# Two-layer graph network on one Trainium2 core: the first layer's column sum of squares moves from VectorE to GpSimd

## The chip, the cores and the metric

The kernel runs on one core of one Trainium2 chip. A core has five engines with their own instruction queues: TensorE (PE in the profile, its weight loads PEld), VectorE (DVE), ScalarE (ACT), GpSimd (POOL) and SyncE (SP). They meet through semaphores. The metric is the device time of one execution in microseconds; lower is better.

## The reference, cut to what matters

Two layers work on 50,000 nodes with 256 features and 25,000 edges. The first layer makes a filter for each edge, multiplies it with the source node's row, sums the messages per target node, sends the sums through a small network and normalises each column over all nodes; so it needs, for every column, the sum of h and the sum of its squares.

```python
filt = silu(rbf @ Wf1 + bf1) @ Wf2 + bf2
msg = x[col] * filt
agg = segment_sum(msg, row, num_segments=N)
h = silu(agg @ Wu1 + bu1) @ Wu2 + bu2
mean = h.mean(0); var = square(h - mean).mean(0)
x1 = layernorm(x + x + gamma * (h - mean) * rsqrt(var + 1e-5) + beta)
```

The second layer takes a segment maximum over edges of a linear map of source and target rows, adds it and normalises each row again. The change doesn't touch it.

## The kernel before, in words

Edges are first sorted by their target node: counted, ranked and scattered into a table in memory, together with their filter rows. Then comes the first layer, over 49 tiles of 512 sorted edges (four groups of 128 in the partitions, 256 features each); then the column normalisation; then a pass over all 50,000 nodes; then the second layer over the same 49 tiles.

Every engine has its own software pipeline, written with a helper that takes (lag, stage) pairs: in step c a stage with lag k works on tile c - k, in the order of the list, and the middle steps stand in a hardware loop of four steps. In the first layer:

- SyncE loads a tile's sorted rows and their following keys (`load_edges`).
- GpSimd (`gather0`, L521) waits for the tile's row numbers from VectorE (`ends`) and issues four indirect gathers of 128 node rows each (L504) into one of two buffers of `gathered`.
- VectorE has, in each step, `ends` (L1142, tile c: row numbers to integers), `message_rows` (L1194, tile c - 1: gathered rows times filter rows), `sum_messages` (L1206, tile c - 2: two segmented scans from PSUM), `d_and_stats` (tile c - 4) and `tails` (L1150 to L1157, tile c: four tiny instructions that find each row's last edge).
- TensorE transposes the "goes on" flags (L714, after `tails`), runs the first product (L725), transposes messages (L747) and runs the second product (L736).
- ScalarE applies the nonlinearity (L898), squares (L906), issues the store of the rows (L912) and copies the transposed flags (L890).

`d_and_stats` is the place of the change. It adds a bias row to the product (L1177, two instructions, from PSUM to `d_rows`), adds the rows that are a node's last edge to the accumulator `acc_d` (L1185, four instructions of 128x256, all operands in SBUF), waits for the four squares that ScalarE writes to `sq`, and adds these to `acc_q` in one 128x1024 instruction (L1188):

```python
dve.wait_ge(L["sq"], 4 * (t.n + 1))
dve.tensor_tensor(acc_q[:, :, :], acc_q[:, :, :], sq[:, s, :, :], ALU.add).then_inc(L["stats"], 1)
```

The semaphore `stats` counts tiles done. ScalarE's `squares` waits for it before it writes over a buffer of `sq` (there are two); TensorE waits for all 49 before it sums both accumulators over the partitions (L758), and GpSimd before it turns to the node pass (L536 and L541). VectorE runs in order, so the wait for the squares also kept `tails` of a later tile from writing over the `is_last` flags that ScalarE's squares still read.

Of the kernel before, what the change touches and what calls it, by code (L numbers as in the profile page):

```python
# [25 lines left out]
ALU = mybir.AluOpType  # L26
# [3 lines left out]
SUB = 4  # L30
# [22 lines left out]
def pipeline(eng, count, unroll, stages):  # L53

    lags = max(lag for lag, _ in stages)

    def step(c, k=None):  # L60
        for lag, body in stages:
            if k is not None or 0 <= c - lag < count:
                body(Tile(c - lag, unroll, k))

    first = lags + max(unroll, 2)
    rounds = (count - 1 - first) // unroll
    for c in range(first):
        step(c)
    with eng.Fori(0, rounds) as k:
        for j in range(unroll):  # L70
            step(first + j, k)
    for c in range(first + rounds * unroll, count + lags):
        step(c)


def wait(eng, sem, value, most=None):

    if isinstance(value, int):
        if most is not None:
            value = min(value, most)  # L80
        if value <= 0:
            return
    eng.wait_ge(sem, value)


def build(nc, x, src, dst, attr, wf1, bf1, wf2, bf2, wu1, bu1, wu2, bu2, gamma, beta,
# [4 lines left out]
    NT = -(-E // TE)  # L91
# [23 lines left out]
    with ctx:  # L115
        def sb(name, shape, dt=F32):
            return ctx.enter_context(nc.sbuf_tensor(name, shape, dt))
# [4 lines left out]
        def sem(name):  # L122
            return ctx.enter_context(nc.semaphore(name))
# [60 lines left out]
        msg = msg_hot[:, :].rearrange("p (c e) -> p c e", c=KC)  # L184
# [5 lines left out]
        acc_d, acc_q = (acc_earlier[:, i * SUB * D:(i + 1) * SUB * D].rearrange("p (g d) -> p g d", g=SUB)  # L190
                        for i in range(2))
# [22 lines left out]
        same_row = sb("same_row", [P, 2, TE + 1])  # L214
# [13 lines left out]
        agg, zt = (layer_all[:, 2 * i * KC * TE:2 * (i + 1) * KC * TE].rearrange("p (s c e) -> p s c e", s=2, c=KC)  # L228
                   for i in range(2))
        d_rows, sq = (layer_all[:, 2 * i * KC * TE:2 * (i + 1) * KC * TE].rearrange("p (s g d) -> p s g d", s=2, g=SUB)  # L230
                      for i in range(2, 4))
# [11 lines left out]
        stats = sb("stats", [P, SLOTS, R, 6])  # L243
# [39 lines left out]
        def layer_sems(a, names):  # L283
            return {k: sem(f"{k}{a}") for k in names} | {
                "edges_in": [sem(f"edges_in{a}_{i}") for i in range(4)],
                "gathered": [sem(f"gathered{a}_{i}") for i in range(2)],
                "stored": [sem(f"rows_stored{a}_{i}") for i in range(2)]}

        l0 = layer_sems(0, ("same_bank", "same_row", "msg", "msg_bank", "agg", "z_bank", "z", "h_bank", "d", "sq", "stats",
                            "tails", "tail_step", "ends"))  # L290
        l1 = layer_sems(1, ("same_bank", "same_row", "xt_bank", "xt", "xt2_bank", "xt2", "e_bank", "e",
                            "best", "best_bank", "sum", "stats", "moments", "spread", "sd", "inv", "neg", "rows",
# [46 lines left out]
        def _(sp):  # L339
# [27 lines left out]
            for k, (_, j) in enumerate(PAIRS):  # L367
                sp.dma_start(wf1_s[k * G:(k + 1) * G, :], filt_parts[0:G, j, :]).then_inc(s_filt_w, 16)
# [48 lines left out]
        def _(pool):  # L417
# [108 lines left out]
                gather([ends_i[:, t.slot(4), 0, g:g + 1].bitcast(U32) for g in range(SUB)], x,  # L526
                       gathered[:, s], l0["gathered"][s])

            pipeline(pool, NT, 4, [(0, gather0)])

            def gather_nodes(t, rows=P, r=R):
                s = t.slot(SLOTS)
# [10 lines left out]
                        in_offset=bass.IndirectOffsetOnAxis(ap=node_i[0:rows, s, 0, j:j + 1].bitcast(U32), axis=0),  # L543
                        bounds_check=EP - 1, oob_is_err=False).then_inc(nd_gathered[s], 16)

            pool.wait_ge(l0["stats"], NT)
            for i in range(2):
                pool.wait_ge(l0["stored"][i], 16 * ((NT + 1 - i) // 2))
            pipeline(pool, NN + 1, SLOTS, [(0, node_stage(gather_nodes))])
# [38 lines left out]
        def _(pe):  # L588
# [117 lines left out]
            L = l0  # L706
# [44 lines left out]
            pipeline(pe, NT, 4, [(1, same_rows(L, same_bank0)), (3, update_in), (1, messages), (3, update_out)])  # L751


            pe.wait_ge(L["stats"], NT)
            pe.wait_ge(s_order, 3)
            for j, acc in enumerate((acc_d, acc_q)):
                for g in range(SUB):
# [77 lines left out]
        def _(act):  # L835
# [44 lines left out]
            L = l0  # L880
# [18 lines left out]

            def squares(t):  # L900
                s = t.slot(2)
                wait(act, L["stats"], t.n - 1)
                for g in range(SUB):
                    if g % 2 == 0:
                        act.wait_ge(L["d"], 2 * t.n + g // 2 + 1)
                    act.activation(sq[:, s, g, :], d_rows[:, s, g, :], ACT.Square,  # L906
                                   scale=is_last[:, t.slot(4), g:g + 1]).then_inc(L["sq"], 1)

            def store_rows(t):
# [3 lines left out]
                              d_rows[:, s, :, :]).then_inc(L["stored"][s], 16)  # L913

            pipeline(act, NT, 4, [(3, silu_z), (4, squares), (4, store_rows), (1, same_copy(L, same_bank0, L["agg"]))])

            act.wait_ge(s_vector, 7)
# [67 lines left out]
        def _(dve):  # L985
# [158 lines left out]

            def tails(t, L, key):
                q = t.slot(4)
                if L is l1:
                    wait(dve, L["stored"][t.slot(2)], 64 * (t.turn(2) - 1))
                dve.wait_ge(L["edges_in"][q], 32 * t.turn(4) + 32)
                dve.tensor_tensor(goes_on[:, q, :], edge[:, q, :, key], next_key[:, q, :], ALU.is_equal).then_inc(L["tail_step"], 1)  # L1150
                dve.wait_ge(L["tail_step"], 2 * t.n + 1)
                dve.scalar_tensor_tensor(out=tail_f[:, q, :], in0=goes_on[:, q, :], scalar=SKIP, in1=edge[:, q, :, key],
                                         op0=ALU.mult, op1=ALU.add).then_inc(L["tail_step"], 1)
                dve.wait_ge(L["tail_step"], 2 * t.n + 2)
                dve.scalar_tensor_tensor(out=is_last[:, q, :], in0=tail_f[:, q, :], scalar=N - 0.5, in1=ones[:, 0:SUB],
                                         op0=ALU.is_lt, op1=ALU.mult)
                dve.scalar_tensor_tensor(out=tail_i[:, q, :], in0=tail_f[:, q, :], scalar=1.0, in1=tail_f[:, q, :],  # L1157
                                         op0=ALU.mult, op1=ALU.max).then_inc(L["tails"], 1)

            L = l0  # L1160
# [10 lines left out]
            def d_and_stats(t):  # L1171
                s, q = t.slot(2), t.slot(4)
                wait(dve, L["stored"][s], 16 * t.turn(2))
                wait(dve, L["sq"], 4 * (t.n - 1))
                for j in range(2):
                    dve.wait_ge(L["h_bank"], 2 * t.n + j + 1)
                    dve.tensor_tensor(d_rows[:, s, 2 * j:2 * j + 2, :],  # L1177
                                      bank[2 + j][:, :].rearrange("p (g d) -> p g d", g=2),
                                      shift[:, :].rearrange("p (a d) -> p a d", a=1).to_broadcast([P, 2, D]),
                                      ALU.add).then_inc(L["d"], 1)  # L1180
                wait(dve, L["stats"], t.n)
                for g in range(SUB):
                    if g % 2 == 0:
                        dve.wait_ge(L["d"], 2 * t.n + g // 2 + 1)
                    dve.scalar_tensor_tensor(out=acc_d[:, g, :], in0=d_rows[:, s, g, :], scalar=is_last[:, q, g:g + 1],  # L1185
                                             in1=acc_d[:, g, :], op0=ALU.mult, op1=ALU.add)
                dve.wait_ge(L["sq"], 4 * (t.n + 1))
                dve.tensor_tensor(acc_q[:, :, :], acc_q[:, :, :], sq[:, s, :, :], ALU.add).then_inc(L["stats"], 1)  # L1188

            def message_rows(t):  # L1190
                s = t.slot(2)
# [5 lines left out]
            def sum_messages(t):  # L1197
# [5 lines left out]
                for c in range(KC):  # L1203
# [3 lines left out]
                                           ALU.add).then_inc(L["agg"], 1)  # L1207

            pipeline(dve, NT, 4, [(0, lambda t: ends(t, L, OTHER0, 1)), (1, message_rows), (2, sum_messages), (4, d_and_stats),
                                  (0, lambda t: tails(t, L, KEY0))])  # L1210

            def node_index(t, rows=P, r=R):
# [34 lines left out]
            for j in range(1, 3):  # L1247
                bn(dve.scalar_tensor_tensor(out=bn_tmp[:, :], in0=shift_parts[:, j, :], scalar=ident[:, j:j + 1],
                                            in1=bn_tmp[:, :], op0=ALU.mult, op1=ALU.add))
# [107 lines left out]
            def max_edges(t):  # L1357
# [5 lines left out]
                for o in range(KC):  # L1363
# [3 lines left out]
                                           ALU.max).then_inc(M["best"], 1)  # L1367

            pipeline(dve, NT, 4, [(0, lambda t: ends(t, M, OTHER1, 2)), (3, last_rows), (2, max_edges), (0, lambda t: tails(t, M, KEY1))])


# [25 lines left out]
```

## Time and profile before

| | |
|---|---|
| median of 3 runs | 2356.32 us (2354.67 to 2357.67) |
| profiled execution | 2355.09 us, span 2353.3 us |
| busy over the span | PE 1910.2 us (81%), DVE 1669.1 (71%), ACT 1013.0 (43%), POOL 1477.2 (63%) |
| first layer's loop | from about 536 to 986 us |
| `acc_q` adds on VectorE (L1188) | 49, from 570.7 to 985.1 us |
| first-layer gathers on GpSimd (L504) | 196, 1.03 us each |

The span is the time from the first to the last instruction of the profiled execution; its own time is 1.8 us more. Busy shares over the whole span mix stages with different limits, so the stage of the change has to be read by itself: by windows of time, by the chain of work that ended last, and by the timeline of one step.

### The profile page before, as it was taken

Reading aid. Unit: us, or ns where it says so; the run is one execution under the profiler, and the core shown is the slowest. Engines: PE = TensorE matmul, PEld = TensorE weight load, DVE = VectorE, ACT = ScalarE, POOL = GpSimd, SP = SyncE. Lnnn points to the kernel's source line nnn. Section 1 sums busy time; section 2 is a strip of 40 time slices with the busy share of each in tenths; the row PEclk is TensorE's granted clock in tenths of the full one; section 3 lists DMA queues with packets and bytes.
Section 4 is the critical chain, followed back from the end, with each engine's and each line's share of the span. In section 5 each row is a group of like instructions: output and inputs, shape, how many; then the busy total and the mean of one; then the engine's idle time right before and its main releaser. Section 6 shows DMA issues by size and latency. Waiting matters only on the chain.

```text
span 2353.3 us, 35305 instructions
## 1 busy us (share of the span) xinstructions
PE 1910.2 (81%) x8271; PEld 1203.0 (51%) x8271; DVE 1669.1 (71%) x5642; ACT 1013.0 (43%) x2163; POOL 1477.2 (63%) x1703
## 2 busy tenths in 40 slices
PE   3699999996999999777777777747877787787775
PEld 2488888874666666432333333315445544445542
DVE  5999999995999998777777777744444444444443
ACT  0033332222344444356767676654444444444442
POOL 2057777775444444376776767647777777777773
PEclk9999999997999999989999999978887888988887
DMA  2011111116666667269999999962333333333331
GB/s 51 31 54 63 68 67 62 63 71 180 174 181 188 178 178 227 78 219 310 311 317 320 312 316 315 307 201 81 79 85 90 93 96 97 97 98 98 99 99 48
DMA packets 242131, 353.21 MB, mean 150 GB/s; under 512 B 109307, under 2 KB 167475, under 8 KB 241962
## 3 DMA queue, kind: packets, MB, share of 16 engines
q0 software_dynamic: 65856, 141.45, 19.5%
q10 hardware_dynamic: 54004, 128.11, 14.8%
q1 hardware_dynamic: 122230, 83.20, 13.6%
q8 instruction: 15, 0.25, 0.0%
q14 instruction: 26, 0.21, 0.0%
HBM read 210.72 MB, written 180.54 MB: 166 GB/s over the span
## 4 chain that ended last, share of the span: by engine, by line
DVE 27%; issue 19%; DMA 18%; POOL 17%; PE 11%; ACT 3%; ACTq 1%; SPq 1%; DVEq 1%; POOLq 1%
POOL gathered_all L504 7%; DMA layer_all<-d_sorted,node_i 6%; DMA out_dram<-node_x_all 5%; DMA gathered_all<-in_x_dram,ends_i 4%; POOL out_dram L513 4%; POOL layer_all L541 3%; DVE msg_hot L1020 3%; POOL node_x_all L504 3%; DVE hot_lo L1025 3%; PE bank L812 3%; DVE picked L1105 3%; PE bank L814 3%; DVE pay_t L1120 2%; DVE layer_all L1206 2%; DMA node_x_all<-x_tab,ends_i 2%
## 5 line engine op out<-in xcount | busy, mean ns | idle before, releaser
L541 POOL DMA_INDIRECT layer_all<-d_sorted,node_i x392 | 391.2, 998 | 162.7 <-issue 112.8
L504 POOL DMA_INDIRECT gathered_all<-in_x_dram,ends_i x196 | 202.6, 1033 | 222.0 <-DVE ends_i L1142 170.0
L775 PE MATMUL bank<-layer_all,ident 128*128 128x512 f32 x392 | 213.1, 670 | 121.2 <-DVE layer_all L1281 121.2
L1366 DVE TENSOR_TENSOR_SCAN layer_all<-same_row,layer_all,bank 128x512 f32<-128x512 f32 x96 | 122.8, 1280 | 211.3 <-PE bank L814 211.3
L931 ACT ACTIVATE node_x_all<-bank,neg,inv 128x256 f32<-128x256 f32 x392 | 224.4, 573 | 94.5 <-DVE neg L1312 92.2
L496 POOL DMA_INDIRECT sorted<-pay_t,place_i x196 | 193.1, 985 | 88.8 <-issue 82.5
L513 POOL DMA_INDIRECT out_dram<-layer_all,tail_i x196 | 195.6, 998 | 78.9 <-issue 57.3
L504 POOL DMA_INDIRECT gathered_all<-x_tab,ends_i x196 | 188.5, 962 | 88.6 <-issue 59.4
L933 ACT ACTIVATE layer_all<-bank,neg,inv 128x256 f32<-128x256 f32 x392 | 225.7, 576 | 0.0
L504 POOL DMA_INDIRECT node_x_all<-x_tab,ends_i x196 | 185.2, 945 | 59.7 <-issue 58.2
L1281 DVE SCALAR_TENSOR_TENSOR layer_all<-layer_all,node_i,bank 128x256 f32<-128x256 f32 x392 | 161.9, 474 | 84.8 <-DMA layer_all<-d_sorted,node_i 84.5
L812 PE MATMUL bank<-h_xt,w_dst 128*128 128x512 f32 x392 | 216.0, 634 | 0.0
L771 PE MATMUL bank<-node_x_all,ident 128*128 128x512 f32 x392 | 206.8, 610 | 0.0
L814 PE MATMUL bank<-h_xt,w_src 128*128 128x512 f32 x392 | 201.3, 595 | 0.0
L775 PEld LDWEIGHTS bank<-layer_all,ident 128*128 128x128 f32 x392 | 72.5, 201 | 248.7 <-DVE layer_all L1281 187.7
L736 PE MATMUL bank<-wu_s,layer_all 128*128 128x256 f32 x784 | 181.4, 384 | 2.1 <-ACT layer_all L898 1.6
L647 PE MATMUL bank<-wf_s,h_xt 128*128 128x256 f32 x784 | 180.4, 383 | 2.1 <-issue 1.3
L725 PE MATMUL bank<-layer_all,wu_s 128*128 128x512 f32 x392 | 180.2, 603 | 0.0
L898 ACT ACTIVATE layer_all<-bank,cols 128x512 f32<-128x512 f32 x98 | 67.4, 687 | 241.3 <-PE bank L725 241.3
L736 PEld LDWEIGHTS bank<-wu_s,layer_all 128*128 128x128 f32 x784 | 145.0, 190 | 30.2 <-ACT layer_all L898 5.2
L979 ACT ACTIVATE layer_all<-layer_all,cols 128x512 f32<-128x512 f32 x98 | 70.7, 721 | 204.6 <-DVE layer_all L1366 204.6
L647 PEld LDWEIGHTS bank<-wf_s,h_xt 128*128 128x128 f32 x784 | 145.1, 190 | 21.4 <-issue 2.6
(186 smaller groups left out, 3961.9 us busy)
## 6 DMA issues: line engine op xcount, KB each, us to landing
node_x_all<-in_x_dram SPq DMA_DIRECT2D x97, 512.0 KB, 5.6
x_tab<-layer_all ACTq DMA_DIRECT2D x97, 512.0 KB, 3.6
out_dram<-node_x_all ACTq DMA_DIRECT2D x97, 512.0 KB, 5.2
edge<-sorted SPq DMA_DIRECT2D x49, 520.0 KB, 4.2
d_sorted<-layer_all ACTq DMA_DIRECT2D x49, 512.0 KB, 3.1
layer_all<-d_sorted,node_i POOLq DMA_INDIRECT x392
sorted<-pay_t,place_i POOLq DMA_INDIRECT x196, 2.5
gathered_all<-in_x_dram,ends_i POOLq DMA_INDIRECT x196
```

Of the source, the lines that this page charges most:

```text
L496: pool.indirect_dma_start(out=table, out_offset=bass.IndirectOffsetOnAxis(ap=place_i[:, s, g:g + 1].bitcast(U32), axis=0), in_=pay_t[:, s, ...
L504: pool.indirect_dma_start(out=to[:, g, :], out_offset=None, in_=table, in_offset=bass.IndirectOffsetOnAxis(ap=idx[g], axis=0)).then_inc(do ...
L513: pool.indirect_dma_start(out=out, out_offset=bass.IndirectOffsetOnAxis(ap=tail_i[:, t.slot(4), g:g + 1].bitcast(U32), axis=0), in_=sq[:, ...
L541: pool.indirect_dma_start(out=node_d[0:rows, s, j, :], out_offset=None, in_=d_sorted, in_offset=bass.IndirectOffsetOnAxis(ap=node_i[0:rows ...
L647: mm = pe.matmul(filt_bank[j][:, (g % 2) * D:(g % 2 + 1) * D], h1[:, t.slot(2), c, g * P:(g + 1) * P], wf2_s[:, c, :], start=(c == 0), sto ...
L736: mm = pe.matmul(bank[2 + j][:, (g % 2) * D:(g % 2 + 1) * D], zt[:, s, c, g * P:(g + 1) * P], wu2_s[:, c, :], start=(c == 0), stop=(c == K ...
L771: pe.matmul(z[i], ident2[0:rows, 0:rows], node_x[0:rows, s, 2 * i:2 * i + 2, :].rearrange("p a d -> p (a d)"), start=False, stop=False)
L775: pe.matmul(z[i], ident[0:rows, 0:rows], node_d[0:rows, s, 2 * i:2 * i + 2, :].rearrange("p a d -> p (a d)"), start=False, stop=True).then ...
L812: pe.matmul(bank[5 + o][:, :], w_dst[:, c, o * P:(o + 1) * P], xt2[:, s, c, :], start=(c == 0), stop=False)
L814: mm = pe.matmul(bank[5 + o][:, :], w_src[:, c, o * P:(o + 1) * P], xt[:, s, c, :], start=False, stop=(c == KC - 1))
L931: act.activation(node_x[0:rows, s, j, :], z(j, rows), ACT.Identity, scale=inv[0:rows, s, 1, j:j + 1], bias=neg[0:rows, s, 1, j:j + 1])
L933: mm = act.activation(node_d[0:rows, s, j, :], z(j, rows), ACT.Identity, scale=inv[0:rows, s, 0, j:j + 1], bias=neg[0:rows, s, 0, j:j + 1])
```

## The change

VectorE no longer adds `sq` to `acc_q`. GpSimd gets a second stage with lag 4 behind `gather0`: it waits for the four squares of the tile and for its own previous add, and adds `sq` to `acc_q` itself. A new semaphore `stats_q` counts these adds; `stats` now counts the 196 instructions of `acc_d`. Those that waited for `stats` wait for both. Two waits replace what VectorE's order gave: `tails` on VectorE waits for the squares of four tiles before, and `squares` on ScalarE waits for `tails` of its own tile.

```diff
-            pipeline(pool, NT, 4, [(0, gather0)])
+            def sum_squares(t):
+                pool.wait_ge(l0["sq"], 4 * (t.n + 1))
+                wait(pool, l0["stats_q"], t.n)
+                pool.nop(nofuse=True)
+                pool.tensor_tensor(acc_q[:, :, :], acc_q[:, :, :], sq[:, t.slot(2), :, :], ALU.add).then_inc(l0["stats_q"], 1)
+
+            pipeline(pool, NT, 4, [(0, gather0), (4, sum_squares)])
...
-            pool.wait_ge(l0["stats"], NT)
+            pool.wait_ge(l0["stats"], SUB * NT)
+            pool.wait_ge(l0["stats_q"], NT)
...
-            pe.wait_ge(L["stats"], NT)
+            pe.wait_ge(L["stats"], SUB * NT)
+            pe.wait_ge(L["stats_q"], NT)
...
             def squares(t):
                 s = t.slot(2)
-                wait(act, L["stats"], t.n - 1)
+                wait(act, L["stats_q"], t.n - 1)
+                act.wait_ge(L["tails"], t.n + 1)
...
             def tails(t, L, key):
                 q = t.slot(4)
+                if L is l0:
+                    wait(dve, L["sq"], 4 * (t.n - 3))
...
-                wait(dve, L["stats"], t.n)
+                wait(dve, L["stats"], 4 * t.n)
                 for g in range(SUB):
...
                     dve.scalar_tensor_tensor(out=acc_d[:, g, :], in0=d_rows[:, s, g, :], scalar=is_last[:, q, g:g + 1],
-                                             in1=acc_d[:, g, :], op0=ALU.mult, op1=ALU.add)
-                dve.wait_ge(L["sq"], 4 * (t.n + 1))
-                dve.tensor_tensor(acc_q[:, :, :], acc_q[:, :, :], sq[:, s, :, :], ALU.add).then_inc(L["stats"], 1)
+                                             in1=acc_d[:, g, :], op0=ALU.mult, op1=ALU.add).then_inc(L["stats"], 1)
```

## Rows read from the trace of the kernel before

**Rows 1.** Source view of one line: count, ns min/median/max, first and last start.

```profile
L1188 DVE TENSOR_TENSOR acc_earlier<-acc_earlier,layer_all x49: 1207/1218/1226, 570.7 to 985.1; 128x1024 f32<-128x1024 f32 x49
```

**Rows 2.** Windows: stretch, its length, busy us (count) of PE, PEld, DVE, ACT, POOL; clock.

```profile
830.00:890.00 60.00, 59.33 (x253) 38.55 (x252) 55.01 (x105) 25.31 (x56) 28.28 (x29) 1.00 0.64 182
```

**Rows 3.** Chain that ended last, first layer: start, us, what.

```profile
690.72 4.03 DMA gathered_all<-in_x_dram,ends_i
...
725.22 4.14 DMA gathered_all<-in_x_dram,ends_i
```

**Rows 4.** Timeline of one step, 702 to 713 us: start, us, engine, line.

```profile
702.23 0.15 DVE L1150 TENSOR_TENSOR goes_on<-edge,next_key 128x4 bf16<-128x4 f32 x1
...
703.23 0.17 DVE L1142 SCALAR_TENSOR_TENSOR ends_i<-edge 128x4 int32<-128x4 f32 x1 [0.38 <-issue]
703.45 1.23 DVE L1194 TENSOR_TENSOR gathered_all<-gathered_all,edge 128x1024 f32<-128x1024 f32 x1
...
704.16 1.32 POOL L504 DMA_INDIRECT gathered_all<-in_x_dram,ends_i  x1 [4.68 <-DVE ends_i L1142]
...
708.13 1.66 DVE L1185 SCALAR_TENSOR_TENSOR acc_earlier<-layer_all,is_last,acc_earlier 128x256 f32<-128x256 f32 x4
708.29 1.13 POOL L504 DMA_INDIRECT gathered_all<-in_x_dram,ends_i  x1 [0.30 <-issue]
...
708.47 0.90 ACT L906 ACTIVATE layer_all<-layer_all,is_last 128x256 f32<-128x256 f32 x2
...
709.71 1.22 DVE L1188 TENSOR_TENSOR acc_earlier<-acc_earlier,layer_all 128x1024 f32<-128x1024 f32 x1
710.85 0.15 DVE L1150 TENSOR_TENSOR goes_on<-edge,next_key 128x4 bf16<-128x4 f32 x1
...
711.39 0.15 DVE L1142 SCALAR_TENSOR_TENSOR ends_i<-edge 128x4 int32<-128x4 f32 x1
...
712.37 1.23 DVE L1194 TENSOR_TENSOR gathered_all<-gathered_all,edge 128x1024 f32<-128x1024 f32 x1 [0.82 <-DMA gathered_all<-in_x_dram,ends_i]
```

**Rows 5.** Timeline of VectorE, a step without a gather wait or loop branch.

```profile
650.61 0.15 DVE L1150 TENSOR_TENSOR goes_on<-edge,next_key 128x4 bf16<-128x4 f32 x1
...
658.67 0.15 DVE L1150 TENSOR_TENSOR goes_on<-edge,next_key 128x4 bf16<-128x4 f32 x1
```

**Rows 6.** Groups of GpSimd by form: busy us, mean ns | idle before.

```profile
L483 POOL TENSOR_TENSOR attr_left<-attr_left,attr_c 128x80 f32<-128x80 f32 x98 | 36.3, 371 | 14.8 <-POOL attr_c L475 0.7
...
L475 POOL CAST attr_c<-attr_left 128x160 bf16<-128x160 f32 x49 | 17.6, 359 | 6.5
...
L450 POOL TENSOR_TENSOR theta_phi<-theta_phi 128x512 f32<-128x512 f32 x1 | 1.3, 1267 | 4.7 <-DMA rows_b<-in_L_gnn_bf_dram 4.7
```

**Rows 7.** Source view of L1020, 28 to 42 us: count, ns min/median/max.

```profile
L1020 DVE TENSOR_SCALAR msg_hot<-iota_b,parts x20: 253/266/1277, 29.3 to 40.6; 128x196 bf16<-128x196 bf16 x20
```

**Rows 8.** Timelines of VectorE and GpSimd at 35 us, near the start.

```profile
35.51 2.56 DVE L1020 TENSOR_SCALAR msg_hot<-iota_b,parts 128x196 bf16<-128x196 bf16 x4
35.63 1.27 POOL L450 TENSOR_TENSOR theta_phi<-theta_phi 128x512 f32<-128x512 f32 x1 [4.71 <-DMA rows_b<-in_L_gnn_bf_dram]
```

**Rows 9.** Timeline of VectorE and GpSimd at 114 us.

```profile
114.41 1.34 DVE L1040 TENSOR_TENSOR_SCAN incl<-ones,cnt_s 128x256 f32<-128x256 f32 x2
114.66 0.55 POOL L475 CAST attr_c<-attr_left 128x160 bf16<-128x160 f32 x1
```

**Rows 10.** Timelines at 124 us: GpSimd's cast, then VectorE.

```profile
124.26 0.46 POOL L475 CAST attr_c<-attr_left 128x240 bf16<-128x240 f32 x1
...
124.39 0.46 DVE L1078 SCALAR_TENSOR_TENSOR acc_earlier<-high_row,parts,before_b 128x128 bf16<-128x128 bf16 x1
```

**Rows 11.** Source view of L1078, 300 to 330 us.

```profile
L1078 DVE SCALAR_TENSOR_TENSOR acc_earlier<-high_row,parts,before_b x13: 337/338/339, 299.9 to 324.1; 128x128 bf16<-128x128 bf16 x13
```

**Rows 12.** Timeline at the first layer's end.

```profile
985.14 1.22 DVE L1188 TENSOR_TENSOR acc_earlier<-acc_earlier,layer_all 128x1024 f32<-128x1024 f32 x1
...
986.71 0.95 POOL L536 MEMSET layer_all<- 128x1024 f32 x1 [31.66 <-DMA d_sorted<-layer_all]
```

More of the change, by code:

```diff
@@ L287, in layer_sems @@
                 "stored": [sem(f"rows_stored{a}_{i}") for i in range(2)]}
-        l0 = layer_sems(0, ("same_bank", "same_row", "msg", "msg_bank", "agg", "z_bank", "z", "h_bank", "d", "sq", "stats",
+        l0 = layer_sems(0, ("same_bank", "same_row", "msg", "msg_bank", "agg", "z_bank", "z", "h_bank", "d", "sq", "stats", "stats_q",
                             "tails", "tail_step", "ends"))
```

## The prediction

> **What bounds the kernel now.** The change touches one stage, the first layer's loop over 49 tiles, so I read that stage alone, in four views.
>
> The source view of the add that is removed gives the pace: 49 adds from 570.7 to 985.1 us, that is 414.4 us over 48 steps, 8.63 us a step [rows 1]. The windows inside the loop show two engines near full: of 60 us PE is busy 59.33 and DVE 55.01, at a granted clock of 1.00 (2.4 GHz), while POOL is busy 28.28 [rows 2]. So DVE's saving can't be taken further than PE allows: by this window PE needs 59.33/60 x 8.63 = 8.53 us a step.
>
> The chain of waits says which loop sets the pace. It passes through a landing gather in every second step: 690.72, once between, and 725.22, 34.50 us for four tiles, again 8.63 each [rows 3]. The timeline shows why. `ends` at 703.23 lets POOL issue its gathers from 704.16, the last until 709.42; the rows have landed when `message_rows` starts at 712.37, after an idle 0.82 us: 9.14 us from `ends` to `message_rows`, and 8.21 from POOL's first gather [rows 4]. DVE waits for that in about every second step. The other steps run at DVE's own pace: 8.06 us between two `goes_on` [rows 5], and 8.62 (702.23 to 710.85) where the loop of four steps branches [rows 4]. DVE alone, without gather waits, needs (3 x 8.06 + 8.62)/4 = 8.20 us a step.
>
> Last, the order of work about the removed add [rows 4]: the four `acc_d` instructions run from 708.13 to 709.79, ScalarE's last square ends at 709.37, POOL's last gather at 709.42, the old add starts at 709.71, and the tiny instructions of `tails` follow it from 710.85, then `ends` at 711.39. So POOL's new add becomes possible just as DVE turns from `acc_d` to `tails`. That coincidence decides the case.
>
> **The change part by part.**
>
> *Removed from DVE:* the add holds the queue from 709.71 to 710.85, 1.14 us [rows 4]. DVE's own step falls from 8.20 to 7.06.
>
> *Added to POOL:* one 128x1024 f32 add a tile, with both inputs in SBUF. The trace has no such instruction there; the nearest are the same operation at 128x512, 1.267 us, and at 128x80, 0.371 [rows 6]. The slope is (1267 - 371)/432 = 2.07 ns an element, so 1.267 + 512 x 2.07 = 2.33 us; doubling the 512 row gives 2.53, a bound from above, and the line 2.3 one from below. I take 2.37, a little over the line, since the 80-element mean holds some lengthened ones. The Trainium skill, GPSIMD Engine Reference, § 3.1, has 4497 ns for such an add of 2048 elements; half of it, an estimate of 2.25 us, would take some 5 us off the sum below. No row here shows that size.
>
> *What the add does to DVE:* POOL's and DVE's instructions are not independent in this trace. Of twenty L1020 on DVE the median takes 0.266 us and one takes 1.277 [rows 7]; the group of four that starts at 35.51 is the stretched one (2.56 us), and POOL's 1.27 us add starts in it, at 35.63 [rows 8]. One DVE instruction so stood for as long as POOL's add ran. That is one kind of DVE instruction, with one input. The kind that matters, with two inputs in SBUF, shows it only with short partners: L1078 takes 0.338 us undisturbed [rows 11] and 0.46 when it starts inside a cast of POOL; it ends 0.13 us after the cast, at 124.85 against 124.72 [rows 10]. The other way round, a POOL cast that falls on DVE's scan of two SBUF inputs takes 0.55 us against a mean of 0.359 [rows 6, 9]. The rows fit one engine standing still until the other has finished, but no POOL instruction over 0.5 us meets a two-input DVE instruction here. The Trainium skill, SBUF — State Buffer, § Who interferes with whom, says of this pair (a DVE instruction with two SBUF inputs, a GpSimd instruction that reads SBUF) that the second to come stands until the first is through. By that rule the whole add blocks DVE, as I take it; were it not so here, the sum would be that of the second rival.
>
> `tails`, `ends` and `message_rows`, the next six DVE instructions, all take two SBUF inputs. So the block: the add can start at 709.42 plus the gap between two POOL instructions, about 0.14, that is 709.56, while the last `acc_d` runs to 709.79. It ends between 709.56 + 2.37 = 711.93 and 709.79 + 2.37 = 712.16; `goes_on`, which would have ended at 709.71 + 0.15 = 709.86, ends just after. Block: 2.1 to 2.4 us, taken as 2.25; with the bounds of the add's length 2.05 to 2.55.
>
> *DVE's new step:* 7.06 + 2.25 = 9.31 us (9.11 to 9.61), against 8.63 now. What else is late? The gathers: 9.14 us from `ends` to `message_rows` against a step of 9.31, so they no longer make DVE wait; POOL's add is over before the next `ends`, so it doesn't delay the next gathers either. PE with 8.53 has 0.78 us of slack in a step; a lower granted clock would use that up first. ScalarE, busy 25.31 of 60 us [rows 2], only gets two waits for things long done. The waits added on DVE cost nothing: `tails` waits for squares that end at 709.37, before `acc_d` does. More counts on `stats` are carried by instructions that exist.
>
> *The sum:* `acc_d` and `tails` meet in 45 steps (tails of tiles 4 to 48): 45 x (9.31 - 8.63) = +30.6 us (21.6 to 44). At the end the last add can't start before 985.2, so it ends at 987.5, where the node pass now starts on POOL at 986.71 [rows 12]: +0.6 to +0.8. Together +31 on the profiled execution's 2355.09 us: 2386. The median of the runs lies 1.23 above it: **2387 us**, with 2378 to 2401 as this case's own range.
>
> **The rivals.**
>
> 1. *DVE keeps the port.* If DVE's run of two-input instructions holds off POOL until `message_rows` has ended, the add falls beside the scans and DVE loses nothing directly; the gathers do. `ends` would come at 710.25, `message_rows` end at 711.7, the add at 714.1, the next gathers start at 714.2 and land 8.21 later at 722.4: two steps in 722.4 - 703.45 = 18.95, 9.48 each, +38 us: 2395. For it: DVE is ahead in time by 0.15 us. Against: `tails` waits on its own results with small gaps, and POOL's cast got through while two scans ran back to back [rows 9]. 8%.
>
> 2. *Nobody blocks (not slower).* The add then runs beside DVE from 709.56 to 711.93. DVE's step is 7.06, but POOL is busy when `ends` comes at 710.25, so the next gathers start at about 712.07 instead of 711.2 and the rows are there at 720.28: two steps in 16.83, with the branch's share 17.1, 8.55 each. PE's 8.53 stands just under it. 45 x (8.55 - 8.63) + 0.7 = -3 us: 2353 (2349 to 2357). The saving on DVE is paid back in POOL's queue. It decides as soon as the block is under 8.63 - 7.06 = 1.57 us. For it: the two-input kind is seen blocked for 0.12 us at most. Against: the one long POOL add in the trace stopped DVE for its whole length [rows 7, 8]. 16%.
>
> 3. *A partial block*, 1.57 to 2.05 us, if the port is let go between parts of the add: 2357 to 2377. 10%.
>
> That the add isn't moved at all can't be: it stands in GpSimd's program.
>
> **How the numbers follow.** The forecast has 66%, the rivals 8, 16 and 10. The likeliest time is 2387. From 2356 to 2404 lie the forecast's range, most of the first and the third rival: about 8 in 10; left out is nearly all of the second and what would be still slower. A measurement can tell 0.2%, about 4.7 us, from no change. Faster than 2351.6 needs the second rival's better half or a cheaper add: 8%. Within: the rest of the second and the start of the third: 12%. Slower: 80%.
>
> **What would show it.** Right: no DVE row on L1188; POOL rows of 2.3 to 2.6 us starting as the last square ends; L1150, 0.15 us now, with rows near 2.3 us, each ending just behind POOL's add; steps of 9.3 us; PE windows at 92% (8.53/9.31) instead of 99; the chain passing through POOL's add and DVE instead of the landing gathers. Wrong: L1150 unchanged and steps of 8.5 with a longer wait for gathers (second rival), or long adds that end within the scans (first). What would upset the sum most is the add's length: each 0.1 us is 4.5 us.

## The result, and the profile after

The changed kernel takes 2383.36 us (median of 4 runs, 2381.1 to 2385.28) against 2355.68 for the kernel before on the same chip (4 runs, 2354.67 to 2357.67): a ratio of 1.0116, 95% interval 1.0099 to 1.0134. It is slower by 27.7 us, where 2387 us, +31, was forecast. The profiled executions have spans of 2383.0 and 2353.3 us.

The timeline of one step after, start, us, engine and line, answers to [rows 4]. GpSimd's add is L533; `acc_d` is now L1196, `goes_on` L1161, the second instruction of `tails` L1163, `ends` L1151, `message_rows` L1203.

```profile
708.29 1.66 DVE L1196 SCALAR_TENSOR_TENSOR acc_earlier<-layer_all,is_last,acc_earlier 128x256 f32<-128x256 f32 x4
708.30 3.72 PE L743 MATMUL bank<-wu_s,layer_all 128*128 128x256 f32 x16
708.49 1.11 POOL L504 DMA_INDIRECT gathered_all<-in_x_dram,ends_i  x1 [0.30 <-issue]
...
708.94 0.89 ACT L915 ACTIVATE layer_all<-layer_all,is_last 128x256 f32<-128x256 f32 x2
...
709.87 0.16 DVE L1161 TENSOR_TENSOR goes_on<-edge,next_key 128x4 bf16<-128x4 f32 x1
710.01 2.35 POOL L533 TENSOR_TENSOR acc_earlier<-acc_earlier,layer_all 128x1024 f32<-128x1024 f32 x1 [0.41 <-ACT layer_all L915]
710.07 2.31 DVE L1163 SCALAR_TENSOR_TENSOR tail_f<-goes_on,edge 128x4 f32<-128x4 bf16 x1
712.41 0.16 DVE L1166 SCALAR_TENSOR_TENSOR is_last<-tail_f,ones 128x4 f32<-128x4 f32 x1
...
713.03 0.17 DVE L1151 SCALAR_TENSOR_TENSOR ends_i<-edge 128x4 int32<-128x4 f32 x1 [0.38 <-issue]
713.25 1.23 DVE L1203 TENSOR_TENSOR gathered_all<-gathered_all,edge 128x1024 f32<-128x1024 f32 x1
```

`goes_on` slips through in 0.16 us. The add, which waited for ScalarE's last square (708.94 + 0.89 = 709.83), starts 0.14 us after the start of `goes_on`, and the next instruction, four elements a partition, takes 2.31 us: it ends at 712.38, 0.02 us after the add. DVE has no idle row here; the wait stands inside a busy instruction, so a list of waits doesn't show it.

The source view of the kernel after, 590 to 950 us (count, ns min/median/max, first and last start), shows that this is the rule and not one step:

```profile
L1161 DVE TENSOR_TENSOR goes_on<-edge,next_key x39: 154/161/2322, 589.4 to 941.9; 128x4 bf16<-128x4 f32 x39
...
L1163 DVE SCALAR_TENSOR_TENSOR tail_f<-goes_on,edge x39: 165/2298/2677, 591.8 to 944.2; 128x4 f32<-128x4 bf16 x39
```

In 25 of these 39 steps `tail_f` is caught, in 13 `goes_on` (maximum 2322 ns), and each caught instruction ends 0.01 to 0.03 us behind the add; in one step the add comes later than both. The same view over the whole span has the add and `acc_d`:

```profile
L533 POOL TENSOR_TENSOR acc_earlier<-acc_earlier,layer_all x49: 2344/2354/2431, 570.8 to 1010.3; 128x1024 f32<-128x1024 f32 x49
...
L1196 DVE SCALAR_TENSOR_TENSOR acc_earlier<-layer_all,is_last,acc_earlier x196: 469/477/484, 568.2 to 1009.9; 128x256 f32<-128x256 f32 x196
```

Steps: (941.9 - 589.4)/38 = 9.28 us. The kernel before, the same window:

```profile
L1150 DVE TENSOR_TENSOR goes_on<-edge,next_key x41: 145/154/159, 597.6 to 948.2; 128x4 bf16<-128x4 f32 x41
```

(948.2 - 597.6)/40 = 8.77 us, so a step is 0.51 us longer. All step times below are worked out from such a row, first and last start over the count less one.

The window of the kernel after that answers to [rows 2] (busy us of PE, PEld, DVE, ACT, POOL; clock):

```profile
830.00:890.00 60.00, 54.36 (x236) 36.09 (x235) 59.08 (x94) 22.81 (x53) 43.31 (x33) 1.00 0.61 174
```

DVE is now the full engine, 59.08 of 60 us, with 94 instructions for 105 before; PE is down to 54.36 at an unchanged granted clock of 1.00. The waits, 590 to 970 us (us in total, times, longest), have the gathers nearly gone from DVE's path:

```profile
PEld bank L721 <- DVE tail_i L1168: 47.7, 39, 1.5
...
DVE gathered_all L1203 <- DMA gathered_all<-in_x_dram,ends_i: 5.9, 4, 2.6
```

and the chain that ended last, once gathers in every second step [rows 3], now runs through the stopped instruction in most steps. GpSimd's add itself isn't on it, and between 690 and 735 us it passes one gather:

```profile
691.87 2.31 DVE tail_f L1163
...
699.30 4.28 DMA gathered_all<-in_x_dram,ends_i
...
710.07 2.32 DVE tail_f L1163
```

The loop explains 26 of the 29.7 us between the two spans: `acc_d` runs from 568.2 to 1009.9, in the profile before from 568.1 to 984.7, +25.1; and GpSimd's first fill of the node pass follows 4.0 us behind the last `acc_d` group instead of 3.15, +0.85. The other 3.6 us lie in later stages, which the change doesn't touch; the runs of either kernel differ among themselves by 3 to 4 us.

### The profile page after: what moved, and what is told of

Same layout as the page of the kernel before. It is cut to its first block, busy times and chain, and to the rows that moved or that the text cites. A ratio compares the mean times of both kernels' runs of the same rounds, so it can differ in the third digit from the quotient of the medians.

```text
span 2383.0 us, 35396 instructions
## 1 busy us (share of the span) xinstructions
PE 1903.0 (80%) x8206; PEld 1203.7 (51%) x8271; DVE 1709.6 (72%) x5593; ACT 1010.7 (42%) x2163; POOL 1604.9 (67%) x1752
## 4 chain that ended last, share of the span: by engine, by line
DVE 32%; issue 18%; DMA 16%; POOL 14%; PE 12%; ACT 4%; ACTq 1%; DVEq 1%; SPq 1%; POOLq 1%
DMA layer_all<-d_sorted,node_i 6%; DMA out_dram<-node_x_all 5%; POOL gathered_all L504 4%; DVE layer_all L1215 4%; PE bank L820 3%; POOL out_dram L513 3%; PE bank L822 3%; DVE msg_hot L1029 3%; POOL layer_all L547 3%; DVE hot_lo L1034 3%; DVE tail_f L1163 3%; DMA node_x_all<-x_tab,ends_i 3%; POOL node_x_all L504 3%; DVE picked L1114 2%; DVE pay_t L1129 2%
## 5 line engine op out<-in xcount | busy, mean ns | idle before, releaser
L504 POOL DMA_INDIRECT gathered_all<-in_x_dram,ends_i x196 | 210.8, 1076 | 114.1 <-DVE ends_i L1151 59.3
L779 PE MATMUL bank<-node_x_all,ident 128*128 128x512 f32 x392 | 208.0, 613 | 13.9 <-DVE bn_tmp L1257 12.1
```

The costliest lines, as they stand in the source:

```text
L504: pool.indirect_dma_start(out=to[:, g, :], out_offset=None, in_=table, in_offset=bass.IndirectOffsetOnAxis(ap=idx[g], axis=0)).then_inc(do ...
L779: pe.matmul(z[i], ident2[0:rows, 0:rows], node_x[0:rows, s, 2 * i:2 * i + 2, :].rearrange("p a d -> p (a d)"), start=False, stop=False)
```

## The experiments

Three questions: is it GpSimd's add, the new waits, or GpSimd's late gathers; if the add, is it its reading or its length; and does its place decide. Four kernels ran on one chip, then two and two on two others, each time beside the kernel before; the ratios are the ones to compare across chips.

| run | us | ratio to before (95%) | step, us |
|---|---|---|---|
| no add | 2335.84 | 0.9912 (0.9891 to 0.9933) | 8.30 |
| fill instead of add | 2342.69 | 0.9951 (0.9934 to 0.9967) | 8.47 |
| half the add | 2350.82 | 0.9985 (0.9974 to 0.9997) | 8.68 |
| waits only | 2354.15 | 0.9999 (0.9988 to 1.001) | 8.77 |
| add beside the scans | 2360.09 | 1.0028 (1.0016 to 1.0041) | 8.86 |
| early `ends`, add on DVE | 2333.68 | 0.992 (0.9903 to 0.9936) | 8.24 |
| add beside the scans, `ends` first | 2334.37 | 0.9927 (0.9914 to 0.9941) | 8.20 |
| the same, no add | 2332.07 | 0.9913 (0.99 to 0.9927) | 8.21 |

**No add.**

```diff
-                pool.tensor_tensor(acc_q[:, :, :], acc_q[:, :, :], sq[:, t.slot(2), :, :], ALU.add).then_inc(l0["stats_q"], 1)
+                pool.sem_inc(l0["stats_q"], 1)
```

> The changed kernel with GpSimd's add left out (the sums of squares are not formed); all waits stay. Theory (GpSimd's add stops VectorE's two-input instructions): the whole loss goes and VectorE's 1.14 us are gained, so TensorE's 8.53 us a step is next: 2350 us (2346 to 2354). Rival, the added waits cost the time: 2383. Rival, GpSimd's queue is late for its gathers: 2350 too.

Measured 2335.84, below the expected 2350: without the add the loss is gone, and 17 us more than that. `tail_f` is back at 0.165 us with all the waits of the change in place (source view, 590 to 950 us):

```profile
L1163 DVE SCALAR_TENSOR_TENSOR tail_f<-goes_on,edge x42: 164/165/167, 594.7 to 934.8; 128x4 f32<-128x4 bf16 x42
```

TensorE is the floor as expected, but a lower one. Its window:

```profile
830.00:890.00 60.00, 60.00 (x267) 40.97 (x266) 51.36 (x104) 26.37 (x60) 31.15 (x30) 1.00 0.69 198
```

PE is busy 60.00 of 60 us with 267 matmuls where the profile before shows 253 in 59.33 [rows 2]. Most steps are 8.21 us, not the 8.53 that I had taken from that busy share; a few longer ones make the mean of 8.30.

**A fill instead of the add.**

```diff
-                pool.tensor_tensor(acc_q[:, :, :], acc_q[:, :, :], sq[:, t.slot(2), :, :], ALU.add).then_inc(l0["stats_q"], 1)
+                pool.memset(h1_xt[:, 0:2702], 0.0).then_inc(l0["stats_q"], 1)
```

> GpSimd's add is replaced by a fill of 2702 elements a partition, by the slope of the fills in the trace (0.966 us for 1024, 3.354 for 3920) as long as the add, 2.35 us, that reads nothing from SBUF (the sums of squares are not formed). Theory, if what stops VectorE is GpSimd's reading: tails run at 0.15 us an instruction, gathers are late by some 0.9 us, 2353 us (2348 to 2358). If any long GpSimd instruction stops VectorE: 2380 to 2385 with tails of 2.3 us. Rival, GpSimd's queue: 2380 to 2385 with short tails and long waits for gathers.

The fill is as long as the add, and DVE doesn't feel it. Timeline of that run:

```profile
705.56 2.35 POOL L533 MEMSET h_xt<- 128x2702 f32 x1 [0.20 <-ACT layer_all L915]
705.65 0.16 DVE L1161 TENSOR_TENSOR goes_on<-edge,next_key 128x4 bf16<-128x4 f32 x1
705.84 0.17 DVE L1163 SCALAR_TENSOR_TENSOR tail_f<-goes_on,edge 128x4 f32<-128x4 bf16 x1
...
706.19 0.16 DVE L1151 SCALAR_TENSOR_TENSOR ends_i<-edge 128x4 int32<-128x4 f32 x1
708.06 0.95 POOL L504 DMA_INDIRECT gathered_all<-in_x_dram,ends_i  x1
708.47 1.23 DVE L1203 TENSOR_TENSOR gathered_all<-gathered_all,edge 128x1024 f32<-128x1024 f32 x1 [2.12 <-DMA gathered_all<-in_x_dram,ends_i]
```

`tails` stand inside the fill and take 0.16 us. What is late is the gather: `ends` at 706.19, the first gather at 708.06, 1.87 us later, for GpSimd was busy until 707.91; in the step of [rows 4] it was 0.93. DVE waits for landing gathers 49.4 us in 29 steps of this stretch. That is the second rival's mechanism, alone; at 2342.69 it is faster than before, and faster than the expected 2353 (2348 to 2358), which came from the second rival's sum. So GpSimd's being busy doesn't stop DVE. The add differs from the fill in its operation and in reading SBUF; that it is the reading is argued, and the cast of [rows 10], another operation that reads, stopped a two-input instruction as well.

**Half the add.**

```diff
-                pool.tensor_tensor(acc_q[:, :, :], acc_q[:, :, :], sq[:, t.slot(2), :, :], ALU.add).then_inc(l0["stats_q"], 1)
+                pool.tensor_tensor(acc_q[:, 0:2, :], acc_q[:, 0:2, :], sq[:, t.slot(2), 0:2, :], ALU.add).then_inc(l0["stats_q"], 1)
```

> GpSimd adds only two of the four groups, 128x512 instead of 128x1024 (half of the squares are left out). Theory: the block falls from 2.15 us to about 1.05, under the 1.57 at which the change starts to lose, so VectorE's step is 8.1 and TensorE's 8.53 sets the pace: 2351 us (2347 to 2356), not the middle. Rival, a cost in proportion to the work on GpSimd: 2367.

Measured 2350.82, as expected and not the middle, 2367. Source view, 590 to 950 us:

```profile
L1161 DVE TENSOR_TENSOR goes_on<-edge,next_key x41: 152/1229/1241, 595.6 to 942.7; 128x4 bf16<-128x4 f32 x41
...
L533 POOL TENSOR_TENSOR acc_earlier<-acc_earlier,layer_all x41: 1264/1314/1349, 596.1 to 942.8; 128x512 f32<-128x512 f32 x41
```

The block follows the add's length: 1.23 - 0.15 = 1.08 us for an add of 1.31. But it is not TensorE that sets the step of 8.68; DVE waits for gathers 22.1 us in 22 steps between 590 and 950 us, about as the kernel before does (22.8 in 22). My account of it, argued from these waits: while gathers set the pace, two steps are the gather's time plus DVE's work from `message_rows` to the next `ends`. That work lost the 1.14 us of the old add and got a block of 1.08, so next to nothing changes. It was the right time for a reason that I hadn't given.

**Waits only.**

```diff
-            pipeline(pool, NT, 4, [(0, gather0), (4, sum_squares)])
+            pipeline(pool, NT, 4, [(0, gather0)])
...
                                              in1=acc_d[:, g, :], op0=ALU.mult, op1=ALU.add).then_inc(L["stats"], 1)
+                dve.wait_ge(L["sq"], 4 * (t.n + 1))
+                dve.tensor_tensor(acc_q[:, :, :], acc_q[:, :, :], sq[:, s, :, :], ALU.add).then_inc(L["stats_q"], 1)
```

> All new waits and counts of the change, but the add is VectorE's as before. Theory: 2356 us (2353 to 2359), as the kernel before. Rival, the waits cost: up to 2383.

Measured 2354.15, ratio 0.9999: the new waits and counts cost nothing that can be measured here.

**The add beside the scans.** `ends` runs one tile earlier and behind the scans, everything else of DVE one lag later, and GpSimd's add has lag 5. GpSimd then gathers while DVE runs its two-input instructions, and adds while DVE runs the scans (L1215: one input in SBUF, one in PSUM).

```diff
-            pipeline(dve, NT, 4, [(0, lambda t: ends(t, L, OTHER0, 1)), (1, message_rows), (2, sum_messages), (4, d_and_stats),
-                                  (0, lambda t: tails(t, L, KEY0))])
+            pipeline(dve, NT, 4, [(2, message_rows), (3, sum_messages), (0, lambda t: ends(t, L, OTHER0, 1)), (5, d_and_stats),
+                                  (1, lambda t: tails(t, L, KEY0))])
...
-            pipeline(pool, NT, 4, [(0, gather0), (4, sum_squares)])
+            pipeline(pool, NT, 4, [(0, gather0), (5, sum_squares)])
```

> The changed kernel with VectorE's row numbers one tile earlier and between its scans and d_and_stats, so that GpSimd issues gathers while VectorE runs acc_d, tails and message_rows, and adds the squares (lag 5) while VectorE runs the scans, which have one input in SBUF. Same add, other place. Theory (two SBUF inputs against GpSimd's reads): tails at 0.15 us, scans not longer, steps of TensorE's 8.21 us as in the run without the add: 2336 us (2330 to 2345). Rival, any VectorE instruction is stopped: 2375 to 2390 with scans of up to 3 us. Rival, proportional cost of the add on GpSimd: about 2360.

Measured 2360.09, not 2336. `tails` were free and the scans too, but I had put another two-input instruction into the add's way. Timeline, then source view from 590 to 950 us, of that run:

```profile
706.08 2.44 DVE L1215 TENSOR_TENSOR_SCAN layer_all<-same_row,layer_all,bank 128x512 f32<-128x512 f32 x2
...
707.00 2.35 POOL L533 TENSOR_TENSOR acc_earlier<-acc_earlier,layer_all 128x1024 f32<-128x1024 f32 x1
...
708.44 0.95 DVE L1151 SCALAR_TENSOR_TENSOR ends_i<-edge 128x4 int32<-128x4 f32 x1
...
716.02 2.37 POOL L533 TENSOR_TENSOR acc_earlier<-acc_earlier,layer_all 128x1024 f32<-128x1024 f32 x1
716.20 2.22 DVE L1151 SCALAR_TENSOR_TENSOR ends_i<-edge 128x4 int32<-128x4 f32 x1
```

```profile
L1151 DVE SCALAR_TENSOR_TENSOR ends_i<-edge x41: 141/2214/2346, 592.5 to 947.1; 128x4 int32<-128x4 f32 x41
...
L1215 DVE TENSOR_TENSOR_SCAN layer_all<-same_row,layer_all,bank x82: 1247/1262/1275, 590.1 to 945.9; 128x512 f32<-128x512 f32 x82
```

The scans have the 1262 ns that they have in the kernel before, though the add runs over them. `ends` reads the same SBUF words as both inputs, and stands up to 2.3 us. The expectation's time missed by my own placing; what it says of the mechanism held. By time alone the rival of a cost in proportion to GpSimd's work, about 2360, had it right; the rows on `ends` speak against it, and the run with `ends` first tests it.

**Early `ends`, add on DVE.** The first half of that diff on the kernel before.

> The kernel before with the same earlier row numbers; VectorE keeps the add. The wait for gathers goes, so VectorE's own 8.20 us and TensorE's 8.21 set the pace: 2337 to 2345 us. If the place of the row numbers were all that helps, both kernels of this call would be equal; if the gathers were not what paced the kernel before, 2353.

Measured 2333.68. Window:

```profile
650.00:710.00 60.00, 60.00 (x265) 40.53 (x264) 58.36 (x111) 26.01 (x60) 34.64 (x29) 1.00 0.68 197
```

PE is full, DVE's wait for gathers is 0.5 us in two steps, the step is 8.24. So gathers did pace the kernel before; the earlier `ends` alone gives 19 us with the add left on DVE.

**The add beside the scans, `ends` first.**

```diff
-            pipeline(dve, NT, 4, [(2, message_rows), (3, sum_messages), (0, lambda t: ends(t, L, OTHER0, 1)), (5, d_and_stats),
+            pipeline(dve, NT, 4, [(0, lambda t: ends(t, L, OTHER0, 1)), (2, message_rows), (3, sum_messages), (5, d_and_stats),
```

> As the run before with GpSimd's add beside the scans, but the row numbers (two inputs in SBUF) are VectorE's first instruction of a step instead of standing behind the scans, where they met the add. Theory: the last two-input instruction is out of the add's way, rows on the row numbers back at 0.15 us, steps of 8.21 to 8.3 us: 2335 us (2331 to 2342). The add could still reach into acc_d, then acc_d rows are longer than 0.48 us and the steps 8.4 to 8.6: 2342 to 2352. Rival, the add costs GpSimd's time wherever it stands: 2355 to 2362.

Measured 2334.37, 26 us under the add beside the scans (which ran on another chip; by the two ratios 1.0%), by the place of one instruction of 0.15 us. The rival of a cost wherever the add stands had 2355 to 2362. Source view, 590 to 940 us, then one step:

```profile
L1151 DVE SCALAR_TENSOR_TENSOR ends_i<-edge x40: 149/164/167, 597.3 to 917.3; 128x4 int32<-128x4 f32 x40
...
L533 POOL TENSOR_TENSOR acc_earlier<-acc_earlier,layer_all x43: 2351/2380/2393, 592.7 to 932.9; 128x1024 f32<-128x1024 f32 x43
```

```profile
706.28 2.38 POOL L533 TENSOR_TENSOR acc_earlier<-acc_earlier,layer_all 128x1024 f32<-128x1024 f32 x1
706.47 1.26 DVE L1188 TENSOR_TENSOR layer_all<-bank,shift 128x512 f32<-128x512 f32 x2
707.65 2.48 DVE L1196 SCALAR_TENSOR_TENSOR acc_earlier<-layer_all,is_last,acc_earlier 128x256 f32<-128x256 f32 x4
```

The add slides over the bias add (one PSUM input, 1.26 us as ever) and reaches into `acc_d`, whose group takes 2.48 us instead of 1.66. That is a block of 0.8 us in this step; over 40 steps from 600 to 930 us `acc_d` is busy 106.89 us here and 66.45 in the run below without the add, 1.0 us a step. So even in this place the add costs DVE nearly the 1.14 us that it had saved, and the time is as good as it is because TensorE sets the step anyway.

**The same, no add.** The diff of the first run on this kernel.

> The same without GpSimd's add (the sums of squares are not formed): what is left when neither engine adds. If TensorE's 8.21 us a step is the floor, 2333 us (2328 to 2337), no better than with VectorE adding and early row numbers (2333.7). If VectorE still counts, 2320 to 2328.

Measured 2332.07 with steps of 8.21 and DVE busy only 51.71 of 60 us from 650 to 710 us, where PE is busy 60.00: TensorE is the floor, and neither engine's add matters any more. In the same stretch DVE is busy 58.36 us with its own add and 58.45 with the add moved beside the scans. The intervals of the last three runs overlap. So the best version found is the earlier `ends`, 0.8% faster than the kernel before; the moved add brings nothing to it.

## Why the prediction was right, and which of its steps missed

*The mechanism:* held. GpSimd's add becomes possible as DVE turns to `tails`, and a four-element instruction with two SBUF inputs stands until the add is through. One detail was off: `goes_on` was named as the instruction that stands, and in 25 of 39 steps it is the next one, `tail_f`. The prediction had only short partners for this pair and took the full block from the Trainium skill, SBUF — State Buffer, § Who interferes with whom. The rows after agree, 2.30 us against 0.165, and the fill bears out that section's other half, that a GpSimd instruction which only writes doesn't hold such an instruction up: 0.16 us.

*The add's length:* 2.37 forecast, 2.354 measured. The estimate from half of the Trainium skill's 4497 ns (GPSIMD Engine Reference, § 3.1) was 2.25; the trace decides for 2.354.

*The block:* 2.25 forecast; 2.298 - 0.165 = 2.13 measured, inside 2.1 to 2.4. What releases the add was placed wrongly: not GpSimd's last gather, as the sum had it, but mostly ScalarE's last square (36 of the 39 adds wait for it, 12.1 us in all), so that a part of the add runs beside `goes_on` and holds up nothing.

*DVE's step and what a step gained:* 9.31 forecast, 9.28 measured. The base was mis-sized: 8.63 is the mean over all 48 intervals, with the last ones in which no gathers run any more; in the stretch where `tails` and `acc_d` meet it is 8.77. So 0.51 us a step and not 0.68: 45 x 0.51 = 23 of the forecast 30.6 us. The measured 25.1 from first to last `acc_d` includes the steps at both ends.

*The total:* +31 forecast, +29.7 between the two spans and +27.7 between the medians. The steps fell 7.6 us short of their term, and 2.1 us at both ends of the loop and 3.6 us in later stages, which no term of the sum had, made up for most of it. That the total fits this closely is in part luck.

*What else is late:* gathers no longer make DVE wait (5.9 us in all) and PE has slack, as forecast. The new waits cost nothing (ratio 0.9999). The end was forecast at +0.6 to +0.8 and is +0.85.

*PE's floor:* wrong, 8.53 forecast, 8.21 measured in three runs. I worked it out from a busy share of 59.33 in 60, but the busy time of a matmul isn't fixed: 59.33/253 = 0.235 us before and 60.00/267 = 0.225 in the run without the add, both at a granted clock of 1.00. The Trainium skill, Perfetto Trace Analysis, § Tensor Engine Instruction, says that the end of a TensorE instruction is estimated by the profiler and not observed; by that the share could not have carried the floor. The matmul counts, 253 against 267 in 60 us, show the room that the share hid. This didn't touch the forecast, where DVE is the bound, but the 2350 expected of the first experiment, 14 us too high, stood on it.

*The second rival's price:* 2353 was given for it, and the fill, which is that rival without the block, came to 2342.69. Two terms of its sum were off: the base of 8.63 instead of 8.77, 45 x 0.14 = 6.3 us, and its gathers' loop of 8.55, measured 8.47, 45 x 0.08 = 3.6 us.

*The point of decision:* 1.57 us of block was given as where a loss begins. With half the add, 1.08 us of block already gives only 0.15% of gain, since the gathers' loop counts the block as it counted the old add. By that loop the point is the 1.14 us removed; only the run at 1.08 tests it, so the value itself is argued and not shown.

*The first rival* (DVE keeps the port) didn't occur: in 38 of 39 steps the add starts at most 0.14 us before or 0.48 us after the start of `goes_on`, where DVE's instructions follow one another with gaps of 0.04 us (`goes_on` ends at 710.03, `tail_f` starts at 710.07).

Open is what the 3.6 us between the two spans outside the first layer are. They are of the size by which the runs of one kernel differ.

## What to carry to other kernels

Before an elementwise step goes from VectorE to GpSimd, look at which VectorE instructions will run at that moment and how many of their inputs are in SBUF: one with two SBUF inputs, however small, stood here until GpSimd's add was through, while those with one input in PSUM paid nothing. And ask first which loop sets the pace: here it was a gather's latency, and issuing its row numbers one tile earlier gave 19 us, while the moved add, even in its best place, cost DVE nearly as much as it had saved.

## What the runs showed of the hardware that was not expected

- A two-input VectorE instruction of four elements a partition stood some 2.3 us, 2.68 at most, inside its own busy time, with no idle row and no entry among the waits; VectorE's busy time of 59.08 in 60 us was partly waiting.
- Two inputs count as two even when they are the same SBUF words: `ends` reads one operand twice and stood 2.2 us.
- A GpSimd fill of 2.35 us left the same instructions at 0.16 us, and the segmented scans ran at 1262 ns with or without the add beside them.
